# The LayerNorm's added vector folded into the feed-forward bias once a layer, in a windowed-attention stack

### Which function is being tuned?

```python
def ffn_layer(x, g, bln, W1, b1, W2, b2):
    mu = x.mean(-1, keepdims=True)
    var = ((x - mu) ** 2).mean(-1, keepdims=True)
    xn = (x - mu) / jnp.sqrt(var + 1e-05) * g + bln
    hg = xn @ W1 + b1
    a, gate = jnp.split(hg, 2, -1)
    return a * jax.nn.gelu(gate, approximate=False) @ W2 + b2
for i in range(DEPTH):          # 6
    x = attn_layer(shift_tokens(x), Wqkv[i], q_scale[i], k_scale[i], Wo[i]) + x
    x = ffn_layer(shift_tokens(x), ln_g[i], ln_b[i], W1[i], b1[i], W2[i], b2[i]) + x
```

### What was edited?

The LayerNorm's added vector (column 1 of `st.vec`) is no longer added to each tile's `xn`. TensorE multiplies it once a layer by the up weights, in a second bank of `ps_q`, and VectorE adds b1 and writes the sum to `bias`, which the Gelu and the hidden product read in place of b1. Both steps stand in the layer's third period (`m % 4 == 2`), and the feed-forward weights of layers 2 to 5 are issued at step 4, two periods earlier than before.

```diff
+        bias = sb("bias", [P, 2, 2 * FF])
         a_up = ps_q[:, 0:FF * P]
+        ps_bias = ps_q[:, N:N + 2 * FF]
@@ SyncE, weights
-                    if step == 6:
+                    if step == 4:
                         st.load_ff(sp, layer)
@@ TensorE, turn
                     wait(pe, hid_done, FF * (n - 2))
+                    if x == 0:
+                        wait(pe, bias_done, (n + 2) // TILES)
@@ TensorE
+                def project_bias(layer):
+                    pe.wait_ge(st.ff_w[layer % 2], 48 * (layer // 2 + 1))
+                    pe.wait_ge(normed, 2 * (TILES * layer + 2) + 1)
+                    for k in range(2 * FF):
+                        mm = pe.matmul(ps_bias[:, k:k + 1], st.up[:, layer % 2, k, :], st.vec[:, layer % 2, 1:2],
+                                       start=(k == 0), stop=True, skip_group_check=True)
+                    mm.then_inc(bias_proj, 1)
@@ TensorE, period
                     if tail:
                         up(m - 3)
+                    if head and m % TILES == 2:
+                        project_bias(lay(m))
                     if live(m - 2):
                         values(m - 2, 0)
@@ ScalarE
-                    wait(act, xn_half, n)
+                    wait(act, xn_done, n)
@@ ScalarE, gelu
+                    act.wait_ge(bias_done, lay(n) + 1)
                     for k in range(FF):
-                        bias = st.vec[:, lay(n) % 2, 3 + FF + k:4 + FF + k]
-                        act.activation(gel[:, k, :], gate[:, P * k:P * k + P], ACT.Gelu, bias=bias).then_inc(gelu_done, 1)
+                        gate_bias = bias[:, lay(n) % 2, FF + k:FF + k + 1]
+                        act.activation(gel[:, k, :], gate[:, P * k:P * k + P], ACT.Gelu, bias=gate_bias).then_inc(gelu_done, 1)
@@ VectorE, scale_centred
                     dve.scalar_tensor_tensor(out=xn[:, :], in0=small, scalar=st.vec[:, lay(n) % 2, 0:1], in1=rstd[:, :],
-                                             op0=ALU.mult, op1=ALU.mult).then_inc(xn_half, 1)
-                    dve.wait_ge(xn_half, n + 1)
-                    dve.tensor_scalar(xn[:, :], xn[:, :], st.vec[:, lay(n) % 2, 1:2], None, ALU.add).then_inc(xn_done, 1)
+                                             op0=ALU.mult, op1=ALU.mult).then_inc(xn_done, 1)
+
+                def add_bias(layer):
+                    dve.wait_ge(bias_proj, layer + 1)
+                    wait(dve, hid_done, FF * TILES * (layer - 1))
+                    dve.tensor_tensor(bias[:, layer % 2, :], ps_bias, st.vec[:, layer % 2, 3:], ALU.add).then_inc(bias_done, 1)
@@ VectorE, hidden
-                        ... scalar=st.vec[:, lay(n) % 2, 3 + k:4 + k],
+                        ... scalar=bias[:, lay(n) % 2, k:k + 1],
@@ VectorE, period
                     if tail:
                         hidden(m - 3)
+                    if head and m % TILES == 2:
+                        add_bias(lay(m))
                     if head:
                         cosines(m, 1)
```

More of the change, by code:

```diff
@@ L414, in windowed_attention_stack @@
                  "flipped", "band_own", "valued", "o_out", "wo_done", "x1_done", "cen_done", "cen_sq_done",
-                 "var_done", "var_ln", "rstd_done", "xn_half", "xn_done", "gate_done", "a_done", "gelu_done", "hid_done",
-                 "down_done", "x_done")
+                 "var_done", "var_ln", "rstd_done", "xn_done", "gate_done", "a_done", "gelu_done", "hid_done",
+                 "down_done", "x_done", "bias_proj", "bias_done")
         (zeroed, band_zeroed, qk_proj, v_proj, squared, ssq_done, norm_ln, rn_done, normed, cosined, sined, rotated, tables,
@@ L419, in windowed_attention_stack @@
          flipped, band_own, valued, o_out, wo_done, x1_done, cen_done, cen_sq_done,
-         var_done, var_ln, rstd_done, xn_half, xn_done, gate_done, a_done, gelu_done, hid_done,
-         down_done, x_done) = map(sem, names)
+         var_done, var_ln, rstd_done, xn_done, gate_done, a_done, gelu_done, hid_done,
+         down_done, x_done, bias_proj, bias_done) = map(sem, names)
         ZEROED = 5
@@ L818, in hidden @@
                         dve.wait_ge(gelu_done, FF * n + k + 1)
-                        dve.scalar_tensor_tensor(out=hid[:, k, :], in0=a_up[:, P * k:P * k + P], scalar=st.vec[:, lay(n) % 2, 3 + k:4 + k],
+                        dve.scalar_tensor_tensor(out=hid[:, k, :], in0=a_up[:, P * k:P * k + P], scalar=bias[:, lay(n) % 2, k:k + 1],
                                                  in1=gel[:, k, :], op0=ALU.add, op1=ALU.mult).then_inc(hid_done, 1)
```

### Where does the old version spend its time?

The page is one execution under the profiler, slowest core; times in us unless marked ns, Lnnn a source line. Parts: engine busy times, 40 slices in busy tenths (PEclk is TensorE's granted clock), DMA queues, the critical chain, the costliest instruction groups (busy, mean ns, idle before and its releaser), DMA issues. The chain is left out here.

```text
span 665.9 us, 15909 instructions; the slowest of 8 cores (658.1 to 665.9 us)
## 1 busy us (share of the span) xinstructions
PE 538.7 (81%) x6460; PEld 380.2 (57%) x6460; DVE 457.1 (69%) x737; ACT 428.7 (64%) x755; POOL 327.8 (49%) x203
## 2 busy tenths in 40 slices
PE   3447788888899888889888889888898774687874
PEld 2114356666566766667665666666666663464533
DVE  3542777777787678787777778677685414599933
ACT  3243467868777778876787777676776444256863
POOL 0075777665666556755576655656554100133520
PEclk9676799989999889999999899888998766688757
DMA  4900000210102111210112110100100002000000
GB/s 112 308 17 1 15 5 17 88 50 18 49 17 76 46 53 50 86 48 7 53 48 89 50 52 19 33 17 19 53 17 10 9 17 72 1 0 1 0 16 29
DMA packets 15193, 27.80 MB, mean 42 GB/s; under 512 B 4112, under 2 KB 8208, under 8 KB 14352
## 3 DMA queue, kind: packets, MB, share of 16 engines
q1 hardware_dynamic: 15120, 26.79, 14.0%
HBM read 20.36 MB, written 0.13 MB: 31 GB/s over the span
## 5 line engine op out<-in xcount | busy, mean ns | idle before, releaser
L892 POOL TENSOR_TENSOR wa_qkc<-wa_qkc,wa_qks 128x1024 f32<-128x1024 f32 x48 | 114.1, 2377 | 70.6 <-DVE wa_qkc L769 70.0
L886 POOL TENSOR_TENSOR wa_qks<-wa_qkn,wa_tab_s 128x512 f32<-128x512 f32 x96 | 122.7, 1301 | 47.8 <-DVE wa_qkn L760 47.8
L896 POOL TENSOR_TENSOR wa_prob<-wa_prob,wa_srec 128x1024 f32<-128x1024 f32 x24 | 45.6, 1902 | 73.9 <-DVE wa_srec L789 73.9
L754 DVE TENSOR_REDUCE wa_ssq<-wa_sq 128x16 f32<-128x1024 f32 x48 | 57.5, 1197 | 25.6 <-ACT wa_sq L637 25.6
L667 ACT ACTIVATE wa_band<-wa_probT 32x512 f32<-32x512 f32 x96 | 59.9, 624 | 10.0 <-DVE wa_probT L796 8.2
L769 DVE TENSOR_TENSOR wa_qkc<-wa_qkn,wa_tab_c 128x1024 f32<-128x1024 f32 x48 | 65.8, 1371 | 0.1
L584 PE MATMUL wa_ps_t<-wa_xn,st_up 128*128 128x128 f32 x144 | 28.6, 350 | 42.6 <-DVE wa_xn L812 38.7
L553 PE MATMUL wa_ps_vo<-wa_band,wa_v_sb 128*64 128x128 f32 x768 | 60.4, 307 | 1.2 <-ACT wa_band L667 1.2
L819 DVE SCALAR_TENSOR_TENSOR wa_hid<-wa_ps_q,st_vec,wa_gel 128x128 f32<-128x128 f32 x72 | 20.8, 344 | 56.5 <-PE wa_ps_q L584 56.5
L497 PE MATMUL wa_ps_q<-st_qkv,XS 128*128 128x512 f32 x96 | 52.2, 671 | 4.7 <-DVE wa_eps L748 3.0
L553 PEld LDWEIGHTS wa_ps_vo<-wa_band,wa_v_sb 128*64 128x64 f32 x768 | 48.2, 155 | 9.6 <-issue 6.8
(11 more groups left out here) (182 smaller groups left out, 1166.6 us busy)
## 6 DMA issues: line engine op xcount, KB each, us to landing
st_qkv<-in_w_qkv SPq DMA_DIRECT2D x6, 1024.0 KB, 6.9
wa_band<-wa_probT SPq DMA_DIRECT2D x96, 64.0 KB, 2.0
st_qkv<-in_w_qkv SPq DMA_DIRECT2D x6, 512.0 KB, 4.6
st_o<-in_w_o SPq DMA_DIRECT2D x6, 512.0 KB, 3.7
st_up<-in_w_up SPq DMA_DIRECT2D x6, 384.0 KB, 3.4
st_down<-in_w_down SPq DMA_DIRECT2D x6, 192.0 KB, 3.2
st_gain<-in_qk_gain SPq DMA_DIRECT2D x6, 128.0 KB, 3.2
X<-in_x SPq DMA_DIRECT2D x4, 64.0 KB, 3.0
```

What stands on the lines that cost most here:

```text
L754: dve.tensor_reduce(ssq[:, x, :], sq[:, x], AX.X, ALU.add).then_inc(ssq_done, 1)
L886: last = pool.tensor_tensor(qks[:, x, :, to], qkn[:, x, :, src], table, ALU.mult)
L892: pool.tensor_tensor(qkc[:, x], qkc[:, x], qks[:, x], ALU.add).then_inc(rotated, 1)
L896: pool.tensor_tensor(prob[:, n % 2], prob[:, n % 2], srec[:, :].unsqueeze(2).broadcast_to([P, HEADS, 2 * W]), ALU.mult).then_inc(scaled, 1)
```

### How fast was the old version?

| what | value |
|---|---|
| three runs | 668.10, 674.13, 742.34 us (median 674.13) |
| profiled execution, its own time | 668.01 us |
| its span on the slowest core (core 7) | 665.9 us |
| spans of the 8 cores | 658.1 to 665.9 us |
| granted TensorE clock of the cores | 0.879 to 0.893 |
| TensorE matmul busy | 538.7 us (81%) |
| VectorE busy | 457.1 us (69%) |
| ScalarE busy | 428.7 us (64%) |
| GpSimd busy | 327.8 us (49%) |

### Faster or slower?

Change in run time: -4.2%.

| what | before | after |
|---|---|---|
| runs, median | 671.67 us (4 runs) | 642.51 us (641.26 to 643.78, 4 runs) |
| ratio of the two | | 0.9583 (0.9521 to 0.9645) |
| profiled execution | 668.01 us | 642.16 us |
| its span, slowest core | 665.9 us (core 7) | 640.4 us (core 3) |
| granted clock of the cores | 0.879 to 0.893 | 0.903 to 0.929 |

The kernel became 4.2% faster: by the profiled executions 26 us, where 4 were forecast. One of the four runs before was a slow one (742.34 us); it counts in the median, but the ratio is of fast runs alone.

What follows compares the result with a forecast made beforehand. TensorE, working in order nearly without gaps, was taken to set the 19.28 us tile period, idling 1.84 us until the add ended. Saving 12.8 us and adding 9 us gave 4 us less of about 668: 664 us, likely 656 to 672.

Steps and rivals of the forecast that it cites:

- The add is worth 0.59 us of TensorE's waiting in every tile, 12.8 us in all: VectorE's add ahead of each up projection: removing it saves 0.59 us in each of 24 tiles, 12.8 us after end losses.
- The once-a-layer projection costs 1.5 to 1.7 us, wholly on the path, 9 us in all: Twelve one-column passes per layer, between up projection and values, add 1.5 to 1.7 us to TensorE's path, 9 us over six.
- The earlier load costs nothing: Feed-forward weights come two periods earlier, beside 1 MB of q and k weights, wanted two periods after: no cost.
- Net 4 us: Whole kernel: 12.8 us saved by the add less 9 us for the projection, 4 us less of about 668.
- the slow stretch: Trace stretch where six up-projection passes take 1.49 us, against 0.83 to 0.91 at the fast clock; used to price the projection.
- The strongest way to be wrong was a denser TensorE with a lower clock: Slow-clock-priced one-column passes (18 us in all) plus a lower TensorE clock: 673 to 682 us; slower by over 2%: chance 0.04.

### Why was the prediction wrong?

The forecast was 664 us with a range of 656 to 672; the kernel took 642.5 us. The direction was right, the size was a sixth of the truth.

**The main cause: TensorE's granted clock.** In the kernel before, TensorE had 1.85 us of idle time in each tile's period, ahead of the up projection, where it waited for the LayerNorm's last step on VectorE. Right behind some of these the granted clock fell to 0.50 for 3.3 us, and that period took 20.87 instead of 19.27 us. Taking the add off the tile cut the idle time to 1.26 us, and the clock no longer fell in the stack's steady stretch. Shown from both sides: the kernel before, with eight passes of constants filling the idle time and the add still there, took 648.1 us (ratio 0.9649) with a path as long as before; the changed kernel with a needless add put back on each tile had its 1.84 us of idle time and its falls again and took 681.8 us. By the profiled runs, 20.0 of the 25.9 us are what filling the idle time alone gives (668.0 to 648.0), and 5.8 us separate that from the changed kernel (642.2).

Between the first and the 21st `xn` product the sum closes. Undisturbed, the 20 periods before would be 15 x 19.27 + 5 x 18.52 = 381.7 us (with the idle time filled they measured 381.8); the slowest core took 396.5, so the falls cost 14.9 us. After, they took 374.2 us, 7.4 us less than the undisturbed sum, and the two make 22.3 of the 25.5 us by which the span shrank. Of the remaining 3.2 us, 1.7 lie ahead of the first product, where cores of one kernel differ by as much, and 1.5 behind the 21st.

The steps of the prediction, one by one:

- *The add is worth 0.59 us of TensorE's waiting in every tile, 12.8 us in all.* Right in three periods of four: 19.27 to 18.69 us. In a layer's third slot it gave only 0.18 us (18.52 to 18.34 us, by the kernel without the projection), since there TensorE then waits 0.24 us for the hidden product, which the Gelu holds back (its table load of 1.28 us ended at 159.74, the Gelu started at 159.76), and 0.17 us for the new `XS`. In the 20 periods that is 9.6 us.
- *The once-a-layer projection costs 1.5 to 1.7 us, wholly on the path, 9 us in all.* The passes were sized nearly well (1.40 us) and placed wrongly. That the weight loads take most of a pass shows in the trace of the kernel before: they were busy for 0.74 of 0.91 us and for 0.75 of 0.83 us of six passes at a clock of 1.00, and for 1.36 of 1.62 us and 1.40 of 1.49 us at 0.50. In the changed kernel twelve passes of one column took 1.40 us, their loads 1.42 us; the twelve of 128 columns just ahead of them took 1.74 us (0.91 and 0.83). The projection sits in the one period in which TensorE has the least to do (busy for 16.62 of 18.52 us before), and lengthened it by 0.42 us; six times that is 2.5 us. The forecast took the ordinary period of 19.27 us for every slot, while this one took 18.52 us.
- *The earlier load costs nothing.* Right within the noise: alone it gave a ratio of 1.0004 (0.9946 to 1.0063).
- *Net 4 us, with nothing in the sum for a change of the clock.* This is the step that failed. The level of TensorE's clock was taken as fixed, and the slow stretch served only as a price for the projection; in its place the falls were worth 14.9 us in the 20 periods, twice the 7.4 us of the shorter path. With the clock as before, the path's 7.4 us would have left about 661 us, inside the range. The row with the 1.49 us for six passes (clock 0.50) that otherwise took 0.83 us (clock 1.00) stood right behind the very idle time that the change shortens, and was not read as its consequence.
- *The strongest way to be wrong was a denser TensorE with a lower clock.* The reverse holds here: each kernel with less idle time than the one before had a higher clock (0.903 to 0.929, and 0.914 to 0.928 with the idle time filled, against 0.879 to 0.893).

Open stays why, of equal idle times, some bring the fall and others do not, and where between 1.26 and 1.84 us it begins to happen in this kernel. Nor is it shown whether the idle time counts by its own length or by its share of the period: each kernel that shortened it also raised TensorE's busy share, from 17.43 of 19.27 us to 17.43 of 18.69 us by the change and to 18.48 of 19.28 us by the filling.

### What carries over to other kernels?

Before costing a change that shortens or lengthens a wait of TensorE, cut the trace at the period and read the granted clock beside each one: if some periods are longer at 0.92 than their twins at 1.00, the wait may cost twice, and its removal may give back more than its own length. Here the shorter path gave 7.4 us in the 20 periods, and the falls that no longer came 14.9 us. Where the wait can't be shortened, useful or even useless matmuls in it may pay; here 1.2 us of them a period made the kernel 3.5% faster. Work that is done once a layer goes into the period in which its engine waits anyway (here 1.40 us of passes lengthened it by 0.42 us); look at every kind of period, not only at the common one.

### What did the runs show of the hardware that was not expected?

- A TensorE that was busy for 17.4 of 19.3 us still lost its clock (0.50), for 3.3 us at a time, behind single idle times of 1.85 us; with 1.26 us, or with 0.75 us behind a filling, it never did in 20 periods.
- With the same idle time falls came in 7 to 11 of 20 periods, by core, in the kernel before, in 7 to 16 with only a weight load moved, and in 10 to 16 with the add kept in the changed kernel, whose third slot was 0.8 us longer.
- With the add kept in the changed kernel a fall behind one such idle time lasted 10.2 us, in a slot with the one-column passes, and that period took 24.14 us.
- Twelve fp32 passes of one column took 1.40 us (0.12 us each), and the two groups of six passes of 128 columns just ahead of them 0.91 and 0.83 us (0.15 and 0.14 us each): here one column in place of 128 saved about 0.03 us a pass.
